# A graph attention layer on one core: ScalarE divides the accumulators, and GpSimd's DMA adds them to a copy of x

## The chip, the core and the metric

One core of a Trainium2 chip runs the whole layer. The metric is device time in microseconds (us). A core has TensorE for matmuls, VectorE and ScalarE for elementwise work, GpSimd (POOL in the profile) and SyncE (SP), each with an instruction queue of its own, run in order. They meet only at semaphores. SBUF is the working memory of 128 partitions, and PSUM holds what TensorE accumulates. Transfers to and from device memory run on 16 DMA engines, fed by SP's queue and by GpSimd's.

## What is computed

```python
def _L0_gnn_ref(h, adj, W_w, W_b, a):      # N = 8192, F = 256
    Wh = h @ W_w + W_b
    a1 = a[:F_OUT, 0]
    a2 = a[F_OUT:, 0]
    e = jax.nn.leaky_relu((Wh @ a1)[:, None] + (Wh @ a2)[None, :], negative_slope=ALPHA)
    attention = jnp.where(adj > 0, e, NEG)
    attention = jax.nn.softmax(attention, axis=1)
    h_prime = attention @ Wh
    return h_prime

h = jnp.maximum(_layernorm(x, axis=-1), 0.0)
x = x + _L0_gnn_ref(h, adj, L0_gnn_W_w, L0_gnn_W_b, L0_gnn_a)
return x
```

adj is an 8192 x 8192 matrix of int32 zeros and ones, 268 MB. The softmax is never normalised in place: the kernel carries a column of ones beside Wh, so that the matmul that sums the weighted rows sums the weights too, and divides by that sum at the end.

## The kernel before

**Tiling.** After a first phase (layer norm, Wh, exponentials; until about 150 us) the 8192 rows of the output are made in 8 super-rows of 1024 rows. A super-row's 1024 x 257 sums lie in the 8 accumulators `acc[:, m, :]`, all of PSUM. The 8192 columns of adj are taken in units of 256, 32 units to a super-row. Eight units make a chunk (number g), so four chunks make a super-row.

**A unit.** ScalarE's `product` (line 314) makes a row of factors for each of the unit's two column blocks into one of 4 slots of `Wt`. VectorE's `weights` (L490, the instruction at L496) applies the lower bound and the edges of adj. ScalarE's `high` (L326, L338) writes the f16 high part to `Et`, VectorE's `low` (L499, L503) the f16 remainder. TensorE then does 48 matmuls of 257 columns for the unit (L594): two blocks, eight accumulators, three partial products of the split operands. The slots tie the engines together: `high` of a unit waits until TensorE is through the unit four before it, and `product` until that unit's `low` is done.

**adj.** GpSimd's `load_adj` (L245, issue at L251) loads adj in sets of four DMAs that convert int32 to bytes, into 12 buffers. VectorE's `transpose` (L438, L445), called `turn`, turns one set per unit for the chunk that follows.

**The change of super-row.** TensorE's `last_units` (L622) takes units 30 and 31 together, one accumulator after the other, and raises `s_fin` for each. The next super-row's `first_units` (L597) takes units 0 and 1 together in the same way; each accumulator is opened by a matmul with a tiny operand (L605), which waits until that accumulator has been read (`s_ev`). So accumulator 0 can be read while the last ones are still summed. `super_row(0, True)` is written out, and the seven others are one loop on TensorE (`pe.Fori`, L641). All other engines' super-rows are written out.

**finish** (L512) reads the accumulators on VectorE, in two parts of four. It waits for `s_fin` and for x's rows (`s_xr`), takes four reciprocals of the sums of weights (L517), and for each accumulator multiplies by the reciprocal and adds x (L520), all in `xr`. Both parts stand in unit 2 of the new super-row's first chunk, with `weights` of unit 3 between them. SP stores each part of `xr` to the output (L203) when four have been read, and loads the next rows of x into `xr` (L200) once the store has landed. Ahead of these, SP loads the new row of q (L197) when the first product of a super-row is done.

ScalarE's order in a chunk is `high` of unit i+1, then `product` of unit i+4. VectorE's is `weights` of unit i+1, `low` of unit i, `turn` of i.

Of the kernel before, what the change touches and what calls it, by code (L numbers as in the profile page):

```python
# [9 lines left out]
ALU = mybir.AluOpType  # L10
# [17 lines left out]
def gat_layer(nc, x, adj, W_w, W_b, a, out):  # L28
# [8 lines left out]
    N, F = x.shape  # L37
# [4 lines left out]
    NS = N // R  # L42
    M = R // P
    H = M // 2
    NC = 4
    Y = NB // NC
    CW = Y // 4
    NI = Y // 2
# [20 lines left out]
    with ctx:  # L69
# [3 lines left out]
        def sem(name):  # L73
            return ctx.enter_context(nc.semaphore(name))
# [59 lines left out]
        s_rows = [sem(f"adj_loaded{k}") for k in range(R8)]  # L134
        s_qst = sem("q_stored")
        s_q = sem("q_loaded")
        s_xr = [sem(f"x_rows_loaded{k}") for k in range(2)]
        s_out = [sem(f"out_stored{k}") for k in range(2)]

        s_ident = sem("ident_step")  # L140
        s_wsq = sem("w_squares_in_partition")
# [41 lines left out]
        @block.sync  # L183
        def _(sp):
            for k in range(KF):
                sp.dma_start(Wx[:, k, 0:F], W_w[k * P:(k + 1) * P, :]).then_inc(s_par, 16)
            sp.dma_start(bias[:, 0:F], W_b.rearrange("(o f) -> o f", o=1).broadcast_to([P, F])).then_inc(s_par, 16)
            for k in range(2):
                sp.dma_start(a_row[:, k, :], a[k * F:(k + 1) * F, :].rearrange("f o -> o f").broadcast_to([P, F])).then_inc(s_par, 16)

            for k in range(NC):
                xk = x_in[:, k * Y:(k + 1) * Y, :].rearrange("p (w e) f -> p w (e f)", e=4)
                for q in range(NQ):
                    sp.dma_start(xk[QP * q:QP * (q + 1)], x_cols[q, k]).then_inc(s_x[k], 16)

            def load_q(s):
                sp.dma_start(q_bc[s % 2], q_dram.ap()[s:s + 1, :].broadcast_to([P, R])).then_inc(s_q, 16)  # L197

            def load_xr(s, half):
                sp.dma_start(xr[:, half], x_rows[s, half]).then_inc(s_xr[half], 16)  # L200

            def store(s, half):
                sp.dma_start(out_rows[s, half], xr[:, half]).then_inc(s_out[half], 16)  # L203

            sp.wait_ge(s_qn, 1)
            for q in range(NQ):
                sp.dma_start(q_store[q], q_j[QP * q:QP * (q + 1), :].rearrange("p (z e) -> p z e", e=4)).then_inc(s_qst, 16)
            sp.wait_ge(s_qst, 16 * NQ)
            load_q(0)
            sp.wait_ge(s_mean, 1)  # L210
            for s in range(NS):
                if s + 1 < NS:
                    sp.wait_ge(s_W, NK * s + 1)
                    load_q(s + 1)
                if s:
                    for half in range(2):
                        sp.wait_ge(s_ev, M * s - H * (1 - half))
                        store(s - 1, half)
                for half in range(2):
                    if s:  # L220
                        sp.wait_ge(s_out[half], 16 * s)
                    load_xr(s, half)
            for half in range(2):
                sp.wait_ge(s_ev, M * NS - H * (1 - half))
                store(NS - 1, half)
            for half in range(2):
                sp.wait_ge(s_out[half], 16 * NS)

        @block.gpsimd
        def _(pool):  # L230
            nc.gpsimd.memset(ident[:, :], 0.0).then_inc(s_ident, 1)
            pool.wait_ge(s_ident, 1)
            nc.gpsimd.affine_select(out=ident[:, :], in_=ident[:, :], compare_op=ALU.not_equal, fill=1.0, base=0,
                                    pattern=[[-1, P]], channel_multiplier=1).then_inc(s_ident, 1)
            pool.wait_ge(s_wsq, 1)
            nc.gpsimd.partition_all_reduce(sc[:, 1:2], sc[:, 0:1], P, RADD).then_inc(s_wsq_all, 1)

            def add_wh(b, k, first):
                pool.wait_ge(s_wh, b + 1)
                if first:  # L240
                    nc.gpsimd.tensor_copy(wh_sum[:, k, :], wh[:, b, :]).then_inc(s_sum, 1)
                else:
                    pool.wait_ge(s_sum, b - 1)
                    nc.gpsimd.tensor_tensor(wh_sum[:, k, :], wh_sum[:, k, :], wh[:, b, :], ALU.add).then_inc(s_sum, 1)  # L244
            def load_adj(n):  # L245

                if n >= R8:
                    pool.wait_ge(s_T, n - R8 + 1)
                s, k, m = n // NSET, n % NSET // SETS, n % SETS
                for q in range(NQ):  # L250
                    pool.dma_start(rows8[QP * q:QP * (q + 1), n % R8], adj_v[s, m, k, q]).then_inc(s_rows[n % R8], 16)  # L251

            for b in range(NB):
                add_wh(b, b % 2, b < 2)
                if b >= SETS and b % 4 == 0 and b // 4 - 2 < SETS:
                    load_adj(b // 4 - 2)
            pool.wait_ge(s_ext, 1)
            nc.gpsimd.partition_all_reduce(top[:, :], ext[:, :], P, RMAX).then_inc(s_top, 1)
            for n in range(SETS, NSET * NS):
                load_adj(n)  # L260

        @block.scalar
        def _(act):
# [50 lines left out]
            def product(g, i):  # L314

                s, k = g // NC, NI * (g % NC) + i
                if k == 0:
                    act.wait_ge(s_q, 16 * s + 16)
                before = NK * s + k - RING
                if before >= 0:  # L320
                    act.wait_ge(s_E, before + 1)
                for e in range(2):
                    ins = nc.scalar.mul(Wt[:, i % RING, e, :], q_bc[s % 2], r_j[:, 2 * k + e:2 * k + e + 1])  # L323
                ins.then_inc(s_W, 1)

            def high(g, i):  # L326
# [10 lines left out]
                at = 2 * (i % RING)  # L337
                nc.scalar.mul(Et[:, at:at + 2, 0, :], Wt[:, i % RING], SCALE).then_inc(s_H, 1)  # L338

            def x_high(k):  # L340
                for b in (2 * k, 2 * k + 1):
                    if b >= AHEAD:
                        act.wait_ge(s_X, b - AHEAD + 1)
                    nc.scalar.mul(X16[:, b, 0, 0:F1], wh_one[:, b, :], c_j[:, b:b + 1]).then_inc(s_xhi, 1)  # L344
# [7 lines left out]
            act.wait_ge(s_exp, 1)  # L352
            act.wait_ge(s_c, 1)
            x_high(0)
            act.wait_ge(s_sum, NB)
            for i in range(RING):
                product(0, i)
            high(0, 0)
            for g in range(NC * NS):
                for i in range(NI):  # L360
                    later, at = divmod(NI * g + i + RING, NI)
                    after, turn = divmod(NI * g + i + 1, NI)
                    if after < NC:
                        x_high(NI * after + turn)
                    if after < NC * NS:
                        high(after, turn)
                    if later < NC * NS:
                        product(later, at)

        @block.vector  # L370
        def _(dve):
# [137 lines left out]
                    nc.vector.scalar_tensor_tensor(out=X16[:, b, 1, 0:F1], in0=wh_one[:, b, :], scalar=c_j[:, b:b + 1],  # L509
                                                   in1=X16[:, b, 0, 0:F1], op0=ALU.mult, op1=ALU.subtract).then_inc(s_X, 1)  # L510

            def finish(s, half):  # L512

                lo = H * half
                dve.wait_ge(s_fin, M * s + (lo + H))
                dve.wait_ge(s_xr[half], 16 * s + 16)
                nc.vector.reciprocal(rden[:, lo:lo + H], acc[:, lo:lo + H, F]).then_inc(s_rden, 1)  # L517
                dve.wait_ge(s_rden, 2 * s + (half + 1))
                for m in range(lo, lo + H):
                    nc.vector.scalar_tensor_tensor(out=xr[:, half, m - lo, :], in0=acc[:, m, 0:F], scalar=rden[:, m:m + 1],  # L520
                                                   in1=xr[:, half, m - lo, :], op0=ALU.mult, op1=ALU.add).then_inc(s_ev, 1)

            def unit_low(g, i):
                if g < NC:
                    x_low(NI * g + i)
                low(g, i)

            def turn(g, m):

                if g + 1 < NC * NS:  # L530
                    transpose(g + 1, m)

            weights(0, 0)
            for g in range(NC * NS):
                start = g and g % NC == 0
                for i in range(NI):
                    if start and i == 2:
                        finish(g // NC - 1, 0)
                    if i + 1 < NI:
                        weights(g, i + 1)  # L540
                    elif g + 1 < NC * NS:
                        weights(g + 1, 0)
                    if start and i == 2:
                        finish(g // NC - 1, 1)
                    unit_low(g, i)
                    if i < NI - 1:
                        turn(g, i)
                    if i == NI - 2:
                        turn(g, i + 1)
            for half in range(2):  # L550
                finish(NS - 1, half)

        @block.tensor
        def _(pe):
# [108 lines left out]
```

## Time and profile before

| | us |
|---|---|
| median of 3 runs | 1593.36 (1593.07 to 1595.46) |
| the profiled execution, its own time | 1592.53 |
| its span, first to last instruction | 1590.7 |
| TensorE busy in the span | 1464.8 (92%) |
| VectorE busy | 1421.9 (89%) |
| ScalarE busy | 1116.6 (70%) |
| GpSimd busy | 592.6 (37%) |
| mean granted clock of TensorE | 0.970 |

The span is the stretch that the timelines cover; the execution's own time has 1.8 us more around it. A busy share is a mean over the first phase, eight super-rows, seven changes and a tail, and each of these can have another limit. So the views that matter are those of single stretches: the stage table (busy time of each engine, granted clock and DMA share of a stretch), the timeline of one change of super-row, and the list of waits, in which "issue" means that the engine waited for nothing that the profile shows. Changes are counted by the super-row that they lead into, from 1 to 7.

### The profile page before, as it was taken

The page shows a single profiled execution, that of the slowest core. Times are in us where ns is not written, and L with a number is a line of the kernel's source. Part 1 is how long each engine was busy: PE and PEld are TensorE (multiplying, and loading weights), DVE is VectorE, ACT ScalarE, POOL GpSimd, SP SyncE. Part 2 cuts the span into 40 slices and gives each one's busy share as a digit, 9 for nine tenths or more (in the row PEclk, how much of TensorE's full clock was granted, in tenths as well). Part 3 has the DMA queues.
Part 4 walks back from the last instruction along what each step waited for, and adds up shares of the span by engine and source line. Part 5 has one row for each costly group of instructions (what it writes and reads, how often), then busy time and mean ns, then how long its engine had stood idle before and what let it go on. Part 6 is the DMA issues. An engine that isn't in the chain of part 4 may idle for free.

```text
span 1590.7 us, 30593 instructions
## 1 busy us (share of the span) xinstructions
PE 1464.8 (92%) x12740; PEld 1266.0 (80%) x12740; DVE 1421.9 (89%) x1155; ACT 1116.6 (70%) x975; POOL 592.6 (37%) x1096
## 2 busy tenths in 40 slices
PE   3870999989999899999999999989999999989998
PEld 2750887768888788878888788878888888878887
DVE  4655999999999799979999799979999799979994
ACT  3655788868777687758776687758776677758771
POOL 0956333334444344333443344424443344424000
PEclk9995999999999999999999999999999999999999
DMA  9719766677777677776777677766777677767000
GB/s 193 79 10 132 55 43 46 48 94 67 54 52 64 91 52 52 67 95 46 53 53 70 83 56 51 65 92 48 53 54 75 80 51 55 51 87 53 2 1 28
DMA packets 170786, 99.36 MB, mean 62 GB/s; under 512 B 19472, under 2 KB 167568, under 8 KB 170640
## 3 DMA queue, kind: packets, MB, share of 16 engines
q0 software_dynamic: 147456, 67.17, 59.6%
q1 hardware_dynamic: 23184, 30.05, 7.0%
q8 instruction: 115, 1.88, 0.5%
q14 instruction: 31, 0.25, 0.1%
HBM read 290.06 MB, written 8.42 MB: 188 GB/s over the span
## 4 chain that ended last, share of the span: by engine, by line
PE 82%; DVE 11%; issue 3%; DMA 2%; ACT 1%; SPq 0%; DVEq 0%; POOL 0%; ACTq 0%; POOLq 0%
PE acc L594 77%; DVE work L503 4%; PE acc L570 3%; DVE work L496 3%; DVE X L509 1%; DMA work<-in_x 1%; PE acc L562 1%; DMA q_rows<-q_j 1%; DVE adj_cols L445 1%; PE acc L605 1%; ACT work L338 1%; DVE xr L396 1%; ACT work L323 1%; DMA work<-q_rows 0%; DVE xr L520 0%
## 5 line engine op out<-in xcount | busy, mean ns | idle before, releaser
L594 PE MATMUL acc<-X,work 128*128 128x257 f16 x12288 | 1387.9, 275 | 12.9 <-DVE work L503 12.9
L594 PEld LDWEIGHTS acc<-X,work 128*128 128x128 f16 x12288 | 1197.4, 98 | 195.3 <-DVE work L503 16.8
L251 POOL DMA_DIRECT2D adj_rows<-in_adj x1024 | 549.6, 545 | 819.6 <-DVE adj_cols L445 796.1
L338 ACT ACTIVATE work<-work 128x2048 f16<-128x2048 f32 x256 | 488.3, 1908 | 325.7 <-PE acc L594 276.7
L503 DVE SCALAR_TENSOR_TENSOR work<-work 128x2048 f16<-128x2048 f32 x256 | 584.8, 2284 | 64.3 <-ACT work L338 63.6
L496 DVE SCALAR_TENSOR_TENSOR work<-work,sigma,adj_cols 128x2048 f32<-128x2048 f32 x256 | 593.7, 2319 | 19.5 <-issue 16.3
L323 ACT ACTIVATE work<-work,r_j 128x1024 f32<-128x1024 f32 x256 | 278.4, 1135 | 24.9 <-DMA work<-q_rows 16.9
L323 ACT ACTIVATE work<-q_odd,r_j 128x1024 f32<-128x1024 f32 x256 | 278.9, 1136 | 12.1 <-DVE work L503 11.9
L445 DVE STREAM_TRANSPOSE adj_cols<-adj_rows 128x512 int32<-128x512 int32 x256 | 175.8, 697 | 0.0
L605 PE MATMUL acc<-mean_wh,tiny 128*128 128x257 f16 x64 | 19.4, 302 | 70.7 <-DVE work L503 58.9
L570 PE MATMUL acc<-q_odd,xr 128*128 128x258 f32 x256 | 69.1, 394 | 8.2 <-DVE X L414 8.2
L605 PEld LDWEIGHTS acc<-mean_wh,tiny 128*128 128x128 bf16 x64 | 6.7, 104 | 74.1 <-issue 72.7
L414 DVE TENSOR_TENSOR X<-acc,q_odd 128x258 f32<-128x258 f32 (+1 forms) x64 | 26.8, 423 | 34.6 <-PE acc L570 32.4
L570 PEld LDWEIGHTS acc<-q_odd,xr 128*128 128x128 f32 x256 | 45.1, 196 | 13.2 <-DVE X L414 8.9
L344 ACT ACTIVATE X<-X,c_j 128x257 f16<-128x257 f32 x64 | 29.1, 504 | 30.9 <-DVE X L509 29.1
L562 PE MATMUL acc<-q_odd,xr 128*128 128x128 f32 x128 | 25.3, 282 | 27.3 <-ACT xr L280 27.3
L244 POOL TENSOR_TENSOR xr<-xr,X 128x256 f32<-128x256 f32 x62 | 41.1, 683 | 20.3 <-DVE X L414 20.1
L562 PEld LDWEIGHTS acc<-q_odd,xr 128*128 128x128 f32 x128 | 18.5, 146 | 34.6 <-issue 27.9
L280 ACT ACTIVATE xr<-work,xr 128x256 f32 (+1 forms) x64 | 38.3, 600 | 6.0 <-issue 5.2
L287 ACT COPY xr<-acc 128x256 f32<-128x256 f32 x64 | 23.6, 370 | 16.7 <-PE acc L562 12.3
L509 DVE SCALAR_TENSOR_TENSOR X<-X,c_j 128x257 f16<-128x257 f32 x64 | 28.0, 479 | 0.0
L520 DVE SCALAR_TENSOR_TENSOR xr<-acc,rden,xr 128x256 f32<-128x256 f32 x64 | 26.6, 478 | 0.6
(60 smaller groups left out, 53.7 us busy)
## 6 DMA issues: line engine op xcount, KB each, us to landing
adj_rows<-in_adj POOLq DMA_DIRECT2D x1024, 64.0 KB, 3.7
work<-in_x SPq DMA_DIRECT2D x16, 512.0 KB, 22.0
xr<-in_x SPq DMA_DIRECT2D x16, 512.0 KB, 6.1
out<-xr SPq DMA_DIRECT2D x16, 512.0 KB, 4.1
work<-q_rows SPq DMA_DIRECT2D x4, 512.0 KB, 5.7
q_odd<-q_rows SPq DMA_DIRECT2D x4, 512.0 KB, 5.5
q_odd<-in_L_gnn_W_w SPq DMA_DIRECT2D x2, 128.0 KB, 2.1
xr<-in_L_gnn_a SPq DMA_DIRECT2D x2, 128.0 KB, 5.8
```

The lines of the kernel that those rows point to most:

```text
L244: nc.gpsimd.tensor_tensor(wh_sum[:, k, :], wh_sum[:, k, :], wh[:, b, :], ALU.add).then_inc(s_sum, 1)
L251: pool.dma_start(rows8[QP * q:QP * (q + 1), n % R8], adj_v[s, m, k, q]).then_inc(s_rows[n % R8], 16)
L323: ins = nc.scalar.mul(Wt[:, i % RING, e, :], q_bc[s % 2], r_j[:, 2 * k + e:2 * k + e + 1])
L338: nc.scalar.mul(Et[:, at:at + 2, 0, :], Wt[:, i % RING], SCALE).then_inc(s_H, 1)
L445: nc.vector.transpose(rows.rearrange("p w (q r) -> p q w r", q=SQ), rows8[:, n % R8].bitcast(I32).rearrange("p q (w c) -> p q w c", w=CW)) ...
L496: nc.vector.scalar_tensor_tensor(out=slot, in0=slot, scalar=sigma[:, 0:1], in1=edges, op0=ALU.max, op1=ALU.min).then_inc(s_M, 1)
L503: nc.vector.scalar_tensor_tensor(out=Et[:, at:at + 2, 1, :], in0=Wt[:, i % RING], scalar=SCALE, in1=Et[:, at:at + 2, 0, :], op0=ALU.mult, ...
L509: nc.vector.scalar_tensor_tensor(out=X16[:, b, 1, 0:F1], in0=wh_one[:, b, :], scalar=c_j[:, b:b + 1], in1=X16[:, b, 0, 0:F1], op0=ALU.mult ...
L562: ins = nc.tensor.transpose(ps_hT[k][:, c * P:(c + 1) * P], h[:, k, c * P:(c + 1) * P], ident)
L570: ins = nc.tensor.matmul(ps_wh[k][:, 0:F2], hT[:, k, c * P:(c + 1) * P], Wx[:, c, :], start=(c == 0), stop=(c == KF - 1))
L594: return nc.tensor.matmul(acc[:, m, 0:F1], Et[:, 2 * (k % RING) + e, 1 if n == 2 else 0, m * P:(m + 1) * P], X16[:, 2 * k + e, 1 if n == 1 ...
L605: nc.tensor.matmul(acc[:, m, 0:F1], tiny[:, :], mean[:, 0:F1], start=True, stop=False)
```

## The change

x no longer passes through `xr`. At each super-row SP copies x's rows straight to the output in device memory (`copy_x`), right after the load of q, and waits for the copies. VectorE keeps only the reciprocals. ScalarE multiplies each accumulator by its reciprocal into `xr` (`scale`), and GpSimd's queue adds `xr` to the output by a DMA with `accum_op` (`add_out`), after the loads of a certain set of adj, or after all of them for the last super-row.

The order at a change of super-row is new on both elementwise engines. ScalarE: `product` 5, both parts of `scale`, `high` 2, `high` 3, `product` 6. VectorE (`chunk_after_last`): `weights` 3 before `turn` 1, then the first reciprocals, `weights` 4, the second reciprocals, `weights` 5, and only then `low` 2. TensorE's code is the same as before.

```diff
@@ sync @@
-            def load_xr(s, half):
-                sp.dma_start(xr[:, half], x_rows[s, half]).then_inc(s_xr[half], 16)
-
-            def store(s, half):
-                sp.dma_start(out_rows[s, half], xr[:, half]).then_inc(s_out[half], 16)
+            def copy_x(s, half):
+                sp.dma_start(out_rows[s, half], x_rows[s, half]).then_inc(s_copy, 16)
...
-                if s:
-                    for half in range(2):
-                        sp.wait_ge(s_ev, M * s - H * (1 - half))
-                        store(s - 1, half)
                 for half in range(2):
-                    if s:
-                        sp.wait_ge(s_out[half], 16 * s)
-                    load_xr(s, half)
-            for half in range(2):
-                sp.wait_ge(s_ev, M * NS - H * (1 - half))
-                store(NS - 1, half)
-            for half in range(2):
-                sp.wait_ge(s_out[half], 16 * NS)
+                    copy_x(s, half)
+                sp.wait_ge(s_copy, 16 * 2 * (s + 1))
@@ gpsimd @@
+            def add_out(s, half):
+
+                pool.wait_ge(s_copy, 16 * 2 * (s + 1))
+                pool.wait_ge(s_ev, M * s + H * (half + 1))
+                pool.dma_start(out_rows[s, half], xr[:, half], accum_op=ALU.add).then_inc(s_out[half], 16)
+
             for n in range(SETS, NSET * NS):
                 load_adj(n)
+                if n > NSET and n % NSET == 2 * SETS + 6:
+                    for half in range(2):
+                        add_out(n // NSET - 1, half)
+            for half in range(2):
+                add_out(NS - 1, half)
+            for half in range(2):
+                pool.wait_ge(s_out[half], 16 * NS)
@@ scalar @@
+            def scale(s, half):
+
+                if s:
+                    act.wait_ge(s_out[half], 16 * s)
+                act.wait_ge(s_rden, 2 * s + (half + 1))
+                for m in range(H * half, H * half + H):
+                    nc.scalar.mul(xr[:, half, m - H * half, :], acc[:, m, 0:F], rden[:, m:m + 1]).then_inc(s_ev, 1)
+
+            def between_rows(g):
+
+                product(g, 5)
+                for half in range(2):
+                    scale(g // NC - 1, half)
+                high(g, 2)
+
@@ scalar, the loop over units @@
+                    if g and g % NC == 0 and i == 1:
+                        between_rows(g)
+                    if g and g % NC == 0 and i in (1, 2):
+                        if i == 2:
+                            high(g, 3)
+                            product(g, 6)
+                        continue
...
+            for half in range(2):
+                scale(NS - 1, half)
@@ vector @@
-            def finish(s, half):
+            def reciprocals(s, half):
 
                 lo = H * half
                 dve.wait_ge(s_fin, M * s + (lo + H))
-                dve.wait_ge(s_xr[half], 16 * s + 16)
                 nc.vector.reciprocal(rden[:, lo:lo + H], acc[:, lo:lo + H, F]).then_inc(s_rden, 1)
-                dve.wait_ge(s_rden, 2 * s + (half + 1))
-                for m in range(lo, lo + H):
-                    nc.vector.scalar_tensor_tensor(out=xr[:, half, m - lo, :], in0=acc[:, m, 0:F], scalar=rden[:, m:m + 1],
-                                                   in1=xr[:, half, m - lo, :], op0=ALU.mult, op1=ALU.add).then_inc(s_ev, 1)
...
+            def chunk_after_last(g):
+
+
+                weights(g, 1)
+                low(g, 0)
+                turn(g, 0)
+                weights(g, 2)
+                low(g, 1)
+                weights(g, 3)
+                turn(g, 1)
+                reciprocals(g // NC - 1, 0)
+                weights(g, 4)
+                reciprocals(g // NC - 1, 1)
+                weights(g, 5)
+                low(g, 2)
+                turn(g, 2)
+                low(g, 3)
+                weights(g, 6)
+                turn(g, 3)
+                low(g, 4)
+                turn(g, 4)
+                weights(g, 7)
+                low(g, 5)
+                turn(g, 5)
+                low(g, 6)
+                turn(g, 6)
+                turn(g, 7)
+                weights(g + 1, 0)
+                low(g, 7)
```

The other chunks keep the old order, written as a function of its own (`chunk`).

## Rows read from the trace of the kernel before

**Rows 1.** The page's busy times, shares of the span and instruction counts.

```profile
PE 1464.8 (92%) x12740; PEld 1266.0 (80%) x12740; DVE 1421.9 (89%) x1155; ACT 1116.6 (70%) x975; POOL 592.6 (37%) x1096
```

**Rows 2.** Stage table, super-row 3 past its change: us, busy per engine (count), clock, DMA.

```profile
714.00:874.66 160.66, 160.66 (x1453) 140.34 (x1450) 154.59 (x95) 120.60 (x90) 64.33 (x120) 1.00 0.71 54
```

**Rows 3.** Stage table: gaps before and stretches after the changes, with the sums of six.

```profile
697.30:701.07 3.77, 0.01 (x2) 0.01 (x1) 3.57 (x6) 3.67 (x3) 0.00 (x0) 0.81 0.63 188
...
1407.39:1412.42 5.03, 0.01 (x1) 0.00 (x1) 4.82 (x8) 4.93 (x4) 0.00 (x0) 0.72 0.74 211
sum 25.47, PE 0.03 PEld 0.04 DVE 24.01 ACT 24.62 POOL 0.00; mean PE 0.00 PEld 0.01 DVE 4.00 ACT 4.10 POOL 0.00
...
701.07:706.40 5.33, 5.33 (x25) 3.73 (x26) 5.33 (x4) 4.20 (x4) 2.16 (x4) 0.50 0.96 242
...
sum 28.74, PE 28.73 PEld 20.52 DVE 28.74 ACT 21.70 POOL 12.56; mean PE 4.79 PEld 3.42 DVE 4.79 ACT 3.62 POOL 2.09
```

**Rows 4.** List of waits: who waited for whom, us in total, times, longest.

```profile
PEld acc L605 <- issue: 72.7, 7, 45.6
...
PE acc L605 <- DVE work L503: 58.9, 4, 45.2
```

**Rows 5.** Timeline of change 3, all engines: start, duration, engine, line, tiles, [idle before <-releaser].

```profile
688.73 2.29 DVE L503 SCALAR_TENSOR_TENSOR work<-work 128x2048 f16<-128x2048 f32 x1 [0.17 <-ACT work L338]
...
690.94 0.70 DVE L445 STREAM_TRANSPOSE adj_cols<-adj_rows 128x512 int32<-128x512 int32 x1
691.94 2.14 POOL L251 DMA_DIRECT2D adj_rows<-in_adj  x4 [3.17 <-DVE adj_cols L445]
...
692.25 1.66 DVE L520 SCALAR_TENSOR_TENSOR xr<-acc,rden,xr 128x256 f32<-128x256 f32 x4
...
699.34 2.29 DVE L503 SCALAR_TENSOR_TENSOR work<-work 128x2048 f16<-128x2048 f32 x1
...
701.07 0.39 PE L605 MATMUL acc<-mean_wh,tiny 128*128 128x257 f16 x1 [3.77 <-issue]
...
715.46 1.91 ACT L338 ACTIVATE work<-work 128x2048 f16<-128x2048 f32 x1 [10.19 <-PE acc L594]
...
717.40 2.29 DVE L503 SCALAR_TENSOR_TENSOR work<-work 128x2048 f16<-128x2048 f32 x1 [7.86 <-ACT work L338]
```

**Rows 6.** Timeline of TensorE at change 1, where super-row 0's straight code ends.

```profile
349.25 0.27 PE L605 MATMUL acc<-mean_wh,tiny 128*128 128x257 f16 x1
```

**Rows 7.** DMA queues in 4.5 us around change 3, then change 1: packets, MB, share.

```profile
q0 software_dynamic: 258, 0.12, 38.2%
q1 hardware_dynamic: 518, 0.52, 35.1%
q8 instruction: 2, 0.03, 3.1%
...
q0 software_dynamic: 461, 0.21, 77.0%
q1 hardware_dynamic: 222, 0.23, 15.9%
```

**Rows 8.** A copy out of the accumulators (ns min/median/max), and the page's adj queue.

```profile
L287 ACT COPY xr<-acc x64: 350/372/373, 28.0 to 108.3; 128x256 f32<-128x256 f32 x64
...
q0 software_dynamic: 147456, 67.17, 59.6%
```

**Rows 9.** The page's groups for adj: DMA issue and transpose; then landing times of line 251.

```profile
L251 POOL DMA_DIRECT2D adj_rows<-in_adj x1024 | 549.6, 545 | 819.6 <-DVE adj_cols L445 796.1
...
L445 DVE STREAM_TRANSPOSE adj_cols<-adj_rows 128x512 int32<-128x512 int32 x256 | 175.8, 697 | 0.0
...
DMA to landing us min/median/max: 2.8/3.7/17.6
```

**Rows 10.** The tail: timeline of VectorE's last divisions, and the store's line.

```profile
1585.59 1.66 DVE L520 SCALAR_TENSOR_TENSOR xr<-acc,rden,xr 128x256 f32<-128x256 f32 x4
...
L203 SPq DMA_DIRECT2D out<-xr x16: 377/383/384, 348.2 to 1587.3; - x16
```

More of the change, by code:

```diff
@@ L136, in gat_layer @@
         s_q = sem("q_loaded")
-        s_xr = [sem(f"x_rows_loaded{k}") for k in range(2)]
-        s_out = [sem(f"out_stored{k}") for k in range(2)]
+        s_copy = sem("x_copied_to_out")
+        s_out = [sem(f"out_added{k}") for k in range(2)]
         s_ident = sem("ident_step")
@@ L531, in turn, with chunk @@
                     transpose(g + 1, m)
+            def chunk(g):
+                for i in range(NI - 1):
+                    weights(g, i + 1)
+                    unit_low(g, i)
+                    turn(g, i)
+                turn(g, NI - 1)
+                if g + 1 < NC * NS:
+                    weights(g + 1, 0)
+                unit_low(g, NI - 1)
+            def chunk_after_last(g):
[23 more added lines that the diff above has]
+                turn(g, 7)
+                weights(g + 1, 0)
+                low(g, 7)
             weights(0, 0)
             for g in range(NC * NS):
[L535 to L549, printed above, removed]
+                if g and g % NC == 0:
+                    chunk_after_last(g)
+                else:
+                    chunk(g)
             for half in range(2):
-                finish(NS - 1, half)
+                reciprocals(NS - 1, half)
         @block.tensor
```

## The prediction, made before the changed kernel had run

> **What bounds the kernel now.** I read the busy shares first [rows 1]. TensorE leads with 92%, VectorE has 89%, and such averages don't say which of the two a super-row waits for. The stage table answers that [rows 2]: in the middle of a super-row TensorE is busy for all of 160.66 us, at the full clock (1.00, the 2.4 GHz level), with 1453 matmuls of 160.66/1453 = 0.1106 us. VectorE has 6 us of idle time there. So within a super-row the matmuls set the pace, and time can come only from the changes of super-row, from super-row 0 and from the tail.
>
> At six of the seven changes TensorE stands still, 25.47 us in all, from 3.77 to 5.03 us each; afterwards it runs at about half clock (0.50 is the 1.2 GHz level) for some 5 us [rows 3]. Those six stretches hold 147 matmuls (18 to 26 each) in 28.74 us, which at 0.1106 us would be 16.3 us. The slow clock after the stop thus costs 12.5 us, and the six changes cost 38.0 us together. Whether this edit can reach any of that depends on what TensorE stands waiting for. The list of waits is in two minds [rows 4]: the weight loads of line 605 wait for "issue" (72.7 us in 7, of which 45.6 belong to the start), while half of the matmuls are put down to VectorE's line 503.
>
> The timeline of change 3 decides it [rows 5]. The last matmuls end at 697.30, where its gap begins [rows 3]. `first_units` needs units 0 and 1 split (the second `low` ended at 688.73 + 2.29 = 691.02) and one accumulator read (the first division of 692.25 to 693.9). Both are there over 3 us before TensorE is free. The `low` that runs in the gap (699.34 to 701.63) is that of unit 2, since its `high` waited for the end of the super-row; TensorE restarts at 701.07, before this `low` ends. Where the list names line 503, the two only happened to coincide. VectorE, ScalarE and the stores release nothing here.
>
> What sets the six changes apart from the first? The first leads from straight code into the loop, the other six jump back to the loop's head. At change 1 the matmuls go on without a gap [rows 6], although VectorE makes the same divisions there. And around each of the six a 4.5 us window holds two packets on the instruction queue, around change 1 none ([rows 7] has two of the seven windows). So I take the gap for the loop's jump: code is loaded, and TensorE waits for it. The Trainium skill's page "Runtime: NRT & Kernel Launch" (section Instruction fetch mechanics) says that a taken branch to code outside the loaded window stalls the engine until it has been fetched. By that rule the 38.0 us stay; without it they could be VectorE's and would be on offer. The trace agrees with the rule, by the two packets and the gapless change 1.
>
> **The change, part by part.**
>
> *VectorE.* At each change 8 divisions go; four last 1.66 us [rows 5], so VectorE gets 3.3 us free. It has no use for it: a little later it sits idle for 7.86 us before a `low`, as `high` of unit 4 needs TensorE to be through units 0 and 1 (done at about 715.4: the `high` starts at 715.46) [rows 5]. The saved time makes that idle stretch longer. Worth 0.
>
> *ScalarE's and VectorE's new order,* laid on change 3. `low` 1 ends at 691.0; weights 3 to 693.3, transpose to 694.0, first reciprocals to 694.2. ScalarE makes product 5, then four divisions; the nearest row is a copy out of the accumulators of the same 128x256 shape, 0.372 us [rows 8], so 1.5 us, ending about 695.8. The second reciprocals wait for 697.3 and end at 697.5. Behind them in ScalarE's queue are four divisions (to about 699.1), then `high` 2 (1.91 us, to 701.0), then VectorE's `low` 2 (2.29 us), which ends at 703.3 instead of 701.63. TensorE needs unit 2 at 715.4. The delay of 1.7 us has 12 us of cover; even with no gap and no slow clock (6.4 us less) 5.7 us would be left. Accumulator 0 is read at about 694.7 (needed at 697.3), accumulator 4 at 698.0 (needed no earlier than 697.3 + 4 x 1.44 = 703.1). Worth 0.
>
> *Queues.* SP copies x right behind the load of q, some 27 us before a super-row ends, and then waits for the copy; behind that wait stands only the next load of q, which waits for the next super-row anyway. GpSimd's adds stand behind the load that transpose 2 lets go, so the scaling is done when they are reached; the later loads of adj wait for the two issues, 1.1 us (two at 0.545) to 4.3 us (by packets, below). GpSimd is idle for 796 us waiting for transposes, loads run 12 buffers ahead, and no transpose ever waited for one (0.0 idle) [rows 9]. Worth 0.
>
> *The gap.* The change leaves the loop alone but alters the traffic that the fetch meets. In a window around change 3 the stores' queue has 518 packets and 35.1%, that of adj 38.2% [rows 7]. The stores leave; in their place the loads behind transpose 1 go out 2.3 us later, as weights 3 now comes first, and so move further into the gap. I know no row with the one and without the other. The bounds are the shortest and the longest of the six gaps against the mean of 4.25: 6 x (3.77 - 4.25) = -2.9 and 6 x (5.03 - 4.25) = +4.7. With one load more and one less I take 0.
>
> *The tail.* Here every step is exposed. Before: TensorE ends, reciprocals, divisions from 1585.59 to 1587.25, the last store issued at 1587.3 [rows 10], end of the span at 1590.7, so 3.4 us from issue to end. After: four divisions on ScalarE take 1.5 instead of 1.66 us; GpSimd sees a semaphore about 0.30 us after the transpose that sets it ended (691.64 to 691.94 [rows 5]), where SP took 0.05 us. Together +0.1 us. The add itself has no row. An adj load of 64 KB is 128 packets of data, 8 per DMA engine; it takes 2.8 us at least, 0.545 us of it issue [rows 8, 9]. A packet of that queue takes 0.596 x 1590.7 x 16/147456 = 0.103 us [rows 8], so 0.8 us are data and 2.0 us the rest. The add has 512 packets of 1 KB, 32 per engine. Each reads two operands of 1 KB, as much as an adj packet reads of int32 (2 KB), and so I take 0.103 us: 3.3 us. Its issue lies between 0.5 us and four times that, 2.2 us; I add half of the extra, 0.8 us. That gives 2.0 + 0.8 + 3.3 = 6.1 us against 3.4, so +2.7, and +2.8 with the 0.1. Lower bound: packets as quick as those of the store, 0.351 x 4.5 x 16/518 = 0.049 us [rows 7], 1.6 us of data and no extra issue: 3.6 us, +0.3 in all. Upper bound: twice my price per packet and all of the extra issue, 2.0 + 1.6 + 6.6 = 10.2 us, +6.9. The Trainium skill's "Collectives: The Full Stack" (Why ReduceScatter is half of AllGather) says that an adding DMA runs at half the rate of a copy, since it reads two sources. By it the data would take an estimated 2 x 1.6 = 3.2 us, 0.1 us less than by the adj row; no run here shows an add yet.
>
> Sum: 0 + 0 + 0 + 0 + 2.8 us, so 1592.5 becomes 1595.3 for the profiled execution. That lies 0.8 us under the median of the runs shown, 1593.4, and so I forecast 1596.2 for the median.
>
> **The rivals.**
>
> *VectorE holds the gap after all.* Then 38.0 us go, and 1593.4 - 38.0 + 2.8 = 1558. For it: three of six matmul waits name line 503, and twice the restart falls on the end of a `low`. Against it: the restart of change 3 ahead of that end, and change 1. Chance 0.07.
>
> *The add at the end costs its upper bound.* If adding packets take 0.2 us, the tail gives +6.9, 1600.3: slower. It decides as soon as the last add takes 6.5 us from issue to landing (3.4 + 3.2 - 0.1). For it: two reads and a write to the same memory, and descriptors made in software. Against it: the queue is otherwise empty then. Chance 0.2.
>
> *The fetch meets other traffic.* Gaps all like the longest: +4.7 + 2.8, 1600.9, chance 0.08. All like the shortest: -2.9 + 2.8, 1593.3, chance 0.12, of which a third goes further, to gaps below any seen, and ends faster.
>
> **How the numbers follow.** A measurement of this kernel can tell some 0.2% (3.2 us) from no change. The forecast has a chance of 0.53; at +2.8 it lies just inside that bound, so 0.36 of it counts as no change and 0.17 as slower. With the rivals: faster 0.07 + 0.04 = 0.11; no change 0.36 + 0.08 + 0.02 (of the dear add) = 0.46; slower 0.17 + 0.18 + 0.08 = 0.43. The range goes from 1591 (short gaps and a cheap add, 1593.4 - 2.9 + 0.3) to 1602 (dear add, or long gaps, with half a microsecond each of the rest); it leaves out the first rival and both dear ends at once.
>
> **What would show it.** Right: six gaps of about 4.3 us before line 605 with two instruction packets each, matmuls of 0.1106 us elsewhere, VectorE's idle stretch after the change 3 to 4 us longer than 7.86, `low` 2 ending after the restart without TensorE waiting for it, and a last add of about 6 us. Wrong: gaps that shrink by 1 us or more, a wait of TensorE for line 503 or for ScalarE's divisions, a transpose that waits for an adj load behind the adds, or a tail of another length.

## The result, and the profile after

| | before | after |
|---|---|---|
| median, us (10 runs each) | 1594.12 | 1589.67 |
| ratio, 95% interval | | 0.9967 (0.9956 to 0.9979) |
| the profiled execution | 1592.53 | 1588.18 |
| its span | 1590.7 | 1586.4 |
| first opening matmul (line 605, now 655) of super-row 0 | 157.8 | 161.6 |
| super-rows 1 to 7, from change 1 to the last matmul | 1236.1 | 1218.8 |
| tail, from the last matmul to the span's end | 5.3 | 15.4 |

The change is faster by 0.33%, some 5 us by the means of the ten runs (the medians of the table differ by 4.5 us), where I had forecast 2.8 us slower and a range from 1591 to 1602. Two large pieces lie behind the small sum: 17.3 us less in the super-rows, 10.0 us more in the tail. The remaining 2.9 us, that change 1 comes later, belong to the first phase and super-row 0. The trace of before started them earlier than all others here; the traces of the experiments on the kernel before, whose first phase is the same code, have their first opening matmul at 161.0 to 162.1 us too.

The changed kernel's stage table, as in [rows 2, 3]: a stretch inside super-row 3, two of the six gaps with the sum of all, two of the stretches behind them with their sum. Columns are us, busy time of each engine with its count, granted clock, DMA share, GB/s.

```profile
711.00:871.40 160.40, 160.40 (x1451) 140.00 (x1448) 153.53 (x91) 123.25 (x96) 64.66 (x121) 1.00 0.77 65
...
523.14:525.82 2.68, 0.00 (x0) 0.01 (x1) 2.43 (x2) 2.37 (x5) 0.00 (x0) 1.00 0.71 54
...
871.40:874.45 3.05, 0.01 (x1) 0.00 (x1) 2.43 (x2) 2.73 (x5) 0.00 (x0) 1.00 0.64 50
...
sum 17.28, PE 0.02 PEld 0.03 DVE 14.58 ACT 15.37 POOL 0.00; mean PE 0.00 PEld 0.00 DVE 2.43 ACT 2.56 POOL 0.00
...
525.82:528.60 2.78, 2.78 (x25) 2.31 (x26) 1.75 (x1) 2.78 (x2) 0.00 (x0) 1.00 0.02 6
...
874.45:879.00 4.55, 4.55 (x27) 3.40 (x28) 3.88 (x3) 3.99 (x4) 0.67 (x2) 0.62 0.02 4
```

Inside a super-row nothing has moved: 160.40/1451 = 0.1105 us for a matmul, TensorE always busy. The gaps have gone from 25.47 to 17.28 us, and not one reaches the shortest of before. Behind four of the six TensorE now keeps the full clock. Measured from the first opening matmul of a change to the third, against the 2.88 us of two undisturbed groups, the stretches behind the gaps lose 4.7 us where they lost 13.8. Together 8.2 + 9.1 = 17.3 us: all that the super-rows gain lies at these six places.

The timeline of change 3 in the changed kernel, the counterpart of [rows 5]: start, duration, engine, line, tiles, and in brackets the idle time ahead and what ended it.

```profile
690.49 2.35 DVE L521 SCALAR_TENSOR_TENSOR work<-work,sigma,adj_cols 128x2048 f32<-128x2048 f32 x1
...
692.76 0.70 DVE L470 STREAM_TRANSPOSE adj_cols<-adj_rows 128x512 int32<-128x512 int32 x1
...
693.62 1.57 ACT L347 ACTIVATE xr<-acc,rden 128x256 f32<-128x256 f32 x4 [0.82 <-DVE rden L541]
693.76 2.15 POOL L238 DMA_DIRECT2D adj_rows<-in_adj  x4 [5.42 <-DVE adj_cols L470]
...
697.18 1.57 ACT L347 ACTIVATE xr<-acc,rden 128x256 f32<-128x256 f32 x4 [1.98 <-DVE rden L541]
698.62 3.73 ACT L339 ACTIVATE work<-work 128x2048 f16<-128x2048 f32 x2
...
699.86 0.28 PE L655 MATMUL acc<-mean_wh,tiny 128*128 128x257 f16 x1 [3.00 <-issue]
...
700.58 2.29 DVE L528 SCALAR_TENSOR_TENSOR work<-work 128x2048 f16<-128x2048 f32 x1 [1.25 <-ACT work L339]
...
705.93 2.67 POOL L251 DMA_DIRECT2D out<-xr  x2
...
714.15 2.29 DVE L528 SCALAR_TENSOR_TENSOR work<-work 128x2048 f16<-128x2048 f32 x1 [5.61 <-ACT work L339]
```

The matmuls end at 696.86. TensorE restarts at 699.86, again for "issue"; `low` of unit 2 starts only at 700.58 and has nothing to do with it. What differs from before ahead of the restart is the traffic: no store by SP, and the four loads of adj go out at 693.76, 3.1 us ahead of the end, where before they went out at 691.94, 5.4 us ahead. The adds come at 705.93, when TensorE is long under way.

### The profile page after: what moved, and what is told of

Its sections match the earlier page's. It is cut to its first block, busy times and chain, and to the rows that moved or that the text cites. A ratio compares the mean times of both kernels' runs of the same rounds, so it can differ in the third digit from the quotient of the medians.

```text
span 1586.4 us, 30614 instructions
## 1 busy us (share of the span) xinstructions
PE 1456.0 (92%) x12740; PEld 1260.6 (79%) x12740; DVE 1399.2 (88%) x1091; ACT 1134.7 (72%) x1039; POOL 616.3 (39%) x1112
## 4 chain that ended last, share of the span: by engine, by line
PE 81%; DVE 11%; issue 3%; DMA 2%; ACT 2%; SPq 0%; POOL 0%; DVEq 0%; ACTq 0%; POOLq 0%
PE acc L644 76%; DVE work L528 4%; PE acc L620 4%; DVE work L521 3%; DVE X L534 1%; DMA work<-in_x 1%; PE acc L612 1%; DMA q_rows<-q_j 1%; DVE adj_cols L470 1%; ACT xr L347 1%; DVE xr L421 1%; PE acc L655 1%; ACT work L324 1%; DMA work<-q_rows 0%; DVE xr L427 0%
## 5 line engine op out<-in xcount | busy, mean ns | idle before, releaser
L644 PE MATMUL acc<-X,work 128*128 128x257 f16 x12288 | 1376.7, 273 | 13.9 <-DVE work L528 12.9
L251 POOL DMA_DIRECT2D out<-xr x16 | 21.3, 1580 | 120.3 <-ACT xr L347 115.7
L347 ACT ACTIVATE xr<-acc,rden 128x256 f32<-128x256 f32 x64 | 25.1, 475 | 36.5 <-DVE rden L541 36.5
L612 PE MATMUL acc<-q_odd,xr 128*128 128x128 f32 x128 | 25.5, 284 | 27.3 <-ACT xr L281 27.3
```

The source lines that it names most:

```text
L347: nc.scalar.mul(xr[:, half, m - H * half, :], acc[:, m, 0:F], rden[:, m:m + 1]).then_inc(s_ev, 1)
L612: ins = nc.tensor.transpose(ps_hT[k][:, c * P:(c + 1) * P], h[:, k, c * P:(c + 1) * P], ident)
L644: return nc.tensor.matmul(acc[:, m, 0:F1], Et[:, 2 * (k % RING) + e, 1 if n == 2 else 0, m * P:(m + 1) * P], X16[:, 2 * k + e, 1 if n == 1 ...
```

## Experiments

Two theories. **S**: SP's stores cross the code fetch behind TensorE's jump, and their absence shortens it. **A**: the loads behind transpose 1 cross it, and `weights` of unit 3 ahead of that transpose lets the code go first. A rival to both is that there is no fetch, and an engine's earlier result lets TensorE go.

### Each timing alone, in the kernel before

```diff
 b_store_late: SP, at each change
+                    sp.wait_ge(s_E, NK * s + 4)
                     for half in range(2):
                         sp.wait_ge(s_ev, M * s - H * (1 - half))
                         store(s - 1, half)
 b_turn_late: VectorE, in unit 2 of a chunk behind a change, after weights of unit 3
                     if start and i == 2:
+                        turn(g, 1)
                         finish(g // NC - 1, 1)
...
-                    if i < NI - 1:
+                    if i < NI - 1 and not (start and i == 1):
                         turn(g, i)
 b_both_late: both of these
```

> The kernel before, with only SP's two stores at a change (and the loads of x behind them) held until low of unit 3 is done, some 10 us after the matmuls end. Theory S (the stores cross the code fetch of TensorE's jump): the six gaps fall from a mean of 4.25 us to about 2.9 us as in the changed kernel, the slow clock behind them mostly goes, and the time falls by about 16 us, ratio 0.990. Theory A (the loads of adj behind transpose 1 cross the fetch): these loads are where they were, so gaps of 4.0 to 4.3 us and a ratio within 0.998 to 1.002.

> The kernel before, with only transpose 1 moved behind weights 3, so that its loads of adj go out 4 to 5 us later and the fetch can start ahead of them. Theory A: gaps of about 2.9 us and a ratio of about 0.990. Theory S: the stores are where they were, so gaps of 4.0 to 4.3 us and a ratio within 0.998 to 1.002.

> The kernel before with both timings changed and nothing else: stores held until low of unit 3, transpose 1 behind weights 3. VectorE still divides, x still goes through SBUF, SP still stores. If the gain of the changed kernel comes from what the fetch meets alone, this has all of it without the long tail: gaps of 2.3 to 2.9 us and a ratio of 0.990 to 0.992, as the changed kernel with the old tail (0.990). If the work taken from VectorE counts, it stays at 0.994 or above.

| kernel | ratio to before, 95% interval | median, us | six gaps, mean | lost behind them, sum | tail |
|---|---|---|---|---|---|
| before | 1 | 1593.1 to 1594.0 by job | 4.25 | 13.8 | 5.3 |
| b_store_late | 0.9937 (0.9915 to 0.9958) | 1585.31 | 3.42 | 11.8 | 5.3 |
| b_turn_late | 0.9974 (0.9962 to 0.9986) | 1590.23 | 2.54 | 12.3 | 5.3 |
| b_both_late | 0.9908 (0.9891 to 0.9925) | 1578.39 | 2.31 | 7.8 | 5.3 |

(Ratio and median are of all runs, gaps and tail of one profiled execution each.) Neither theory alone is right, since either timing alone shortens the gaps and gains something, and neither gains the 1% that it was to bring. Both together gain 0.92%, 14.7 us, near to the sum of 0.63% and 0.26%. (With the stores the edit holds back the loads of x that follow them; what each is worth is not told apart.) In `b_both_late` VectorE still divides, x still passes through SBUF and SP still stores. So none of the gain at the changes needs ScalarE's divisions, the adding DMA or the time taken off VectorE.

How much each gives is less sure than that it gives something. The profiled execution of `b_turn_late` was the quickest of its ten (1582.55 us), that of `b_store_late` the slowest of its four (1589.16 us), so the gaps of these two rows can't be set against each other. The list of TensorE's waits shows where `b_turn_late` loses again:

```profile
PE acc L606 <- DVE xr L520: 15.2, 6, 2.8
...
PE acc L595 <- issue: 6.7, 6, 1.7
```

The six gaps (put down to a division here, again by coincidence) have 15.2 us, but six more stops inside the next groups cost 6.7 us: the loads of adj, moved by 5 us, now run beside the third code packet, which is through 5.3 to 5.9 us after the end of the matmuls where the changed kernel has it at 4.0 to 4.7 us, and each of the six stops ends 1.2 to 1.6 us after that packet.

### The same in the changed kernel, the other way round

```diff
 a_turn_early: VectorE, chunk_after_last
+                turn(g, 1)
                 weights(g, 3)
-                turn(g, 1)
 a_stores: SP, ahead of copy_x (ScalarE's scale also waits for s_scr)
+                if s:
+                    for half in range(2):
+                        sp.wait_ge(s_ev, M * s - H * (1 - half))
+                        sp.dma_start(scratch[s - 1, half], xr[:, half]).then_inc(s_scr, 16)
+                    sp.wait_ge(s_scr, 32 * s)
 a_quiet: GpSimd, load_adj
+                if n > NSET and n % NSET == 2 * SETS + 5:
+                    pool.wait_ge(s_E, NK * (n // NSET) + 3)
```

> The changed kernel, with only transpose 1 put back ahead of weights 3, so that its loads of adj go out 2.4 us earlier, as in the kernel before. Theory A: the gaps go back from 2.9 us to about 4.2 us, the slow clock returns, and the ratio to the kernel before rises from 0.9967 to about 1.006. Theory S: gaps stay at about 2.9 us, ratio about 0.997.

> The changed kernel with additional stores of both parts of xr by SP to a scratch tensor, at the times at which the kernel before stores to the output; the copies of x follow them, as the loads of x did. Theory S: gaps go back to about 4.2 us and the ratio to about 1.006. Theory A: gaps stay at about 2.9 us, ratio about 0.997. If both count, both this kernel and the one with the early transpose lie between, gaps of 3.3 to 3.8 us.

> The changed kernel, with the loads of adj behind transpose 1 held until low of unit 2 is done, so that neither stores nor loads run while TensorE fetches code. Theory (any data packets ahead of the code lengthen the gap; stores and loads add up): gaps below the 2.9 us of the changed kernel, about 2.3 us, 4 to 6 us less than the changed kernel, ratio 0.993. Rival (2.9 us is the fetch itself): gaps and time as in the changed kernel, 0.9967.

| kernel | ratio to before, 95% interval | median, us | six gaps, mean | lost behind them, sum | tail |
|---|---|---|---|---|---|
| changed kernel | 0.9967 (0.9956 to 0.9979) | 1589.67 | 2.88 | 4.7 | 15.4 |
| a_turn_early | 1.0008 (0.9993 to 1.0022) | 1595.26 | 3.23 | 9.0 | 15.3 |
| a_stores | 1.0015 (1.0002 to 1.0029) | 1595.69 | 3.32 | 9.9 | 15.5 |
| a_quiet | 0.9934 (0.9917 to 0.9951) | 1582.94 | 2.53 | 8.1 | 15.6 |

Either piece of traffic put back costs 0.41% or 0.48%, and the gaps come to 3.2 or 3.3 us, just under and at the lower end of what was expected if both count. (In `a_stores` one gap of 4.71 us makes most of the difference; the five others have a mean of 3.0. With the stores it also moves the copies of x, which there come behind them.) Taking the last piece away as well (`a_quiet`, no store and no load of adj until the restart) gains another 0.33%: 2.9 us was not yet the fetch by itself. Its profiled execution was the slowest of its four (1588.99 us), so its gaps and the loss behind them are likely longer than in the other three.

Where the code packets go shows in the DMA queues at change 4, in the kernel before from 4 to 1 us ahead of the end of its matmuls (874.66):

```profile
DMA packets 444, 0.21 MB, mean 71 GB/s; under 512 B 43, under 2 KB 444, under 8 KB 444
...
q0 software_dynamic: 432, 0.20, 101.3%
q1 hardware_dynamic: 12, 0.01, 1.5%
```

and in the changed kernel from 3 to 2 us ahead of that end (871.40):

```profile
DMA packets 1, 0.02 MB, mean 16 GB/s; under 512 B 0, under 2 KB 0, under 8 KB 0
...
q8 instruction: 1, 0.02, 6.3%
```

In the changed kernel the first code packet starts while nothing else is there, 2.1 to 2.3 us ahead of the end at all six changes; the first packets of adj follow at 1.9 us. In the kernel before the engines are full of adj at that time; the first packet of code starts only in the last 0.5 us ahead of the end at four changes of six, and 1.0 and 1.8 us ahead at the two others.

The second code packet leads further. By the packets' recorded starts and lengths TensorE restarts 1.6 to 1.8 us after this packet has ended, at all twelve such changes of the two kernels, whatever the gap. (In the eight other kernels with the jump this holds for 41 gaps of 48; the seven others have 1.9 to 2.4 us.) It ends 2.1 to 3.3 us after the matmuls in the kernel before, 0.9 to 1.4 us after them in the changed kernel, and 0.5 to 1.0 us after them in `a_quiet`. In the changed kernel it starts 2.1 to 2.7 us behind the first, among the loads of adj; in `a_quiet`, with nothing beside it, 0.3 to 1.2 us behind.

### No jump

```diff
-            with pe.Fori(1, NS) as s:
+            for s in range(1, NS):
                 super_row(s, False)
```

> The kernel before, with TensorE's loop over super-rows 1 to 7 written out, so that it makes no jump; nothing else differs. If the gaps are the fetch of code behind the jump, all six vanish with the slow clock behind them, 25.5 + 13.8 = 39 us by the trace of before: some 1555 us, ratio 0.975 to 0.978. If an engine or a store held TensorE there (rival), gaps of 3.8 us and more stay and the time is within 0.3% of before.

Measured: 1554.82 us, 0.9765 (0.9749 to 0.9782). The stage table from before change 1 to the last matmul:

```profile
349.00:1547.00 1198.00, 1198.00 (x10831) 1047.33 (x10828) 1150.87 (x732) 885.02 (x660) 435.40 (x812) 1.00 0.68 61
```

Seven changes, and TensorE is busy for all of 1198.00 us at the full clock, though stores, loads and divisions run as in the kernel before. Code packets come here too, one of 16 KB about every 14 us, and none of them stops TensorE. That settles what the six stops are: the cost of jumping back to the loop's head, and of the slow clock behind it. What the other engines do at a change is covered.

The same on the changed kernel, with the last super-row finished as in the kernel before (next experiment):

> The changed kernel with TensorE's loop written out and the last super-row finished in the old way. Without a jump the traffic at a change should no longer matter, and VectorE's freed time has no use: the same time as the kernel before with the loop written out, ratio 0.975 to 0.978. If the new order or the freed time is worth something once the gaps are gone, it is below 0.975; if ScalarE's longer chain at a change then comes late, above 0.978.

1556.31 us, 0.9770 (0.9754 to 0.9787): no better than the kernel before with the loop written out. VectorE's busy time from 353 to 1548 us falls to 1128.65, and TensorE's stretch does not change (it is taken from behind change 1, where TensorE waits 0.6 us for ScalarE's first division; at the six other changes it waits for nothing):

```profile
353.00:1548.00 1195.00, 1195.00 (x10804) 1044.86 (x10803) 1128.65 (x674) 896.97 (x713) 454.31 (x825) 1.00 0.69 60
```

### The tail

```diff
 a_tail: the last super-row only
 SP      + sp.dma_start(xr[:, half], x_rows[NS - 1, half]).then_inc(s_xr[half], 16)
 VectorE + nc.vector.scalar_tensor_tensor(out=xr[:, half, m - lo, :], in0=acc[:, m, 0:F], scalar=rden[:, m:m + 1],
                                          in1=xr[:, half, m - lo, :], op0=ALU.mult, op1=ALU.add).then_inc(s_ev, 1)
 SP      + sp.dma_start(out_rows[NS - 1, half], xr[:, half]).then_inc(s_last, 16)
 GpSimd  - add_out(NS - 1, half)
 GpSimd  - pool.wait_ge(s_out[half], 16 * NS)
 ScalarE - scale(NS - 1, half)
...
 a_wait_on_sp: the last waits
 GpSimd  - pool.wait_ge(s_out[half], 16 * NS)
 SP      + sp.wait_ge(s_out[half], 16 * NS)
```

> The changed kernel, with the last super-row finished as in the kernel before (x loaded into xr, divided and added by VectorE, stored by SP); super-rows 0 to 6 still go by the adding DMA. The tail after the last matmul falls from 15.4 to 5.3 us, and the gaps stay at about 2.9 us: ratio 0.990 to 0.991. Were the adds inside the super-rows a cost as well, nothing of it would go here.

> The changed kernel, with the two last waits for the adds on SP instead of GpSimd. The tail of 15.4 us is 3.1 us to the issue, 5.9 us until the add's semaphore, and 6.4 us of GpSimd's own end behind that. If GpSimd's end has a fixed length of about 6 us, it now runs beside the landing and the tail falls by about 5 us, ratio 0.9935. If GpSimd's end itself waits for the add to land and then takes 6 us, the tail stays at 15 us, ratio 0.997.

`a_tail`: 1576.86 us, 0.9900 (0.9884 to 0.9917), tail 5.4 us. The adds inside the super-rows cost nothing that shows, as `b_both_late` without them has 0.9908. Finishing the last super-row by ScalarE's division and GpSimd's add costs 0.67%, about 10.7 us. `a_wait_on_sp`: 1585.85 us, 0.9959 (0.9947 to 0.9972), tail 13.2 us, between the two cases. The timeline of the changed kernel's tail, which answers to [rows 10]:

```profile
1569.73 1.27 PE L644 MATMUL acc<-X,work 128*128 128x257 f16 x10
...
1571.04 0.18 DVE L541 RECIPROCAL rden<-acc 128x4 f32<-128x4 f32 x1 [5.12 <-PE acc L644]
1571.31 1.57 ACT L347 ACTIVATE xr<-acc,rden 128x256 f32<-128x256 f32 x4 [3.73 <-DVE rden L541]
1574.07 1.30 POOL L251 DMA_DIRECT2D out<-xr  x1 [4.61 <-issue]
```

and, from the view of the add's line (251), its 16 issues, and how long they took to land:

```profile
L251 POOL DMA_DIRECT2D out<-xr x16: 1301/1385/1906, 362.7 to 1574.1; - x16
...
DMA to landing us min/median/max: 5.7/7.7/9.8
```

The divisions end at 1572.88 and GpSimd issues at 1574.07, 1.2 us later. The add has landed some 5.9 us after that (GpSimd passes its wait for it at 1579.97), and then comes what I had no term for: the trace records a closing instruction of GpSimd from 1580.21 that lasts 5.95 us, and the span ends at 1586.4. In the kernel before the same instruction ran from 1468.2, 8.1 us long, while TensorE had 117 us to go. With the wait on SP it starts right at the last issue (1571.78) and ends 9.9 us later, 4.0 us after SP has seen the add land (1577.7). In the kernel before it ended at 1476.3, 4.1 us after the last packet of adj (1472.2). So it can start beside a transfer, but where the transfer was still under way it ended some 4 us after it was through, and behind GpSimd's own wait it took another 6 us. Each of the two rests on one or two traces.

## Why the prediction was wrong

*Right: what bounds the kernel.* Inside a super-row the pace is that of the matmuls, and the six gaps are the loop's jump. `b_unroll` removes them, and its 0.9765 is 37.4 us of 1593.2, against the 38.0 us that I had put on the table. The Trainium skill's "Runtime: NRT & Kernel Launch" (Instruction fetch mechanics) has it that a taken branch out of the loaded window stalls an engine until its code has come. These runs agree: six stops of 3.8 to 5.0 us with the jump, none without it, and a restart that follows the second code packet by 1.6 to 1.8 us.

*Right: the worth of VectorE's and ScalarE's work.* It is nil, as `a_unroll_tail` against `b_unroll` and `b_both_late` (0.9908) against `a_tail` (0.9900) show. The schedule laid on change 3 held: `low` 2 was to end 6.0 us after the matmuls, and ended 700.58 + 2.29 - 696.86 = 6.0 us after. No transpose waited for an adj load. Two details missed. VectorE's idle stretch did not grow by 3 to 4 us from 7.86 but fell to 5.61, since TensorE came through units 0 and 1 sooner (2.8 us, counted from the end of the super-row) and the new order puts `weights` 6, 2.3 us, ahead of that wait. And at change 1, which I had not laid out, TensorE waits 0.40 us for ScalarE's first division: VectorE is late there, and `weights` 3 now comes ahead of the reciprocals.

*Wrong: the gap.* The step is "With one load more and one less I take 0", and the bounds taken from the six gaps. I had weighed the two shifts of traffic against each other as if loads that go out later met more of the fetch. In fact they had held up its first packet, and now they come behind it; the stores went as well, so both shifts help. The bounds were worth nothing, as all six gaps of before had the same stores and the same loads in them: their spread says how much a gap varies in that traffic, not what it is without it. And I let the slow clock stand at 12.5 us whatever the gap did. In the trace the gaps gave 8.2 us and the stretches behind them 9.1; by the runs, `a_tail` against before, it is 1.0%, 15.9 us. What came out is thus the case to which I had given a chance of 0.04, gaps below any seen.

*Wrong: the tail.* Forecast +2.8, range +0.3 to +6.9; +10.0 in the trace, +10.7 by the runs. The mis-sized term is not the add: 6.1 us from issue to landing were forecast and some 5.9 measured, its issue 1.3 us as I had it (0.5 + 0.8). Missing were GpSimd's end behind the last transfer, 6.4 us, and its late start, 1.2 us after the divisions where I had 0.30 from its waits between loads. The 3.4 us of a store were SP's, which has no such end.

By the runs the sum was off by 8 us (+2.8 forecast, -5 measured), with two terms wrong in opposite directions: the gap, taken as 0, by 16 us and the tail by 8. That they partly cancelled is luck.

The Trainium skill's "DMA: Bandwidth & Descriptors" (Queues, rings and completion order) says that each DMA engine takes turns between its queues, a whole packet of one before the next, and that such a packet typically holds about 9 to 17 descriptors. If what the profile counts as a packet were such a packet, an estimate of the wait of a code packet would be one of each other queue, 0.1 us of adj and 0.05 us of a store. If what it counts were descriptors, a load of adj would have 147456/1024/16 = 9 of them on each engine, and an estimate of the wait behind these would be 9 x 0.103 = 0.9 us [rows 8, 9]. The mean gaps moved by 0.2 to 1.7 us with either piece of traffic, so the second reading comes nearer, but no run here tells the two apart.

What held a code packet back so long stays open. Open too is when the clock falls: gaps of 2.7 to 3.1 us were followed by the full clock in four cases of six in the changed kernel and by 0.62 and 0.65 in the other two, so the length of the gap alone does not decide it.

## What to carry to other kernels

When an engine waits for "issue" once per loop iteration and not in the pass that was written out, look for packets on the instruction queue in that gap; writing the loop out was worth 2.35% here, seven times the change, and where that can't be done, keep transfers out of the microseconds in which the code is fetched (0.92% in `b_both_late`, by one wait added and one call moved). When six cases share a cause, their spread is no bound for what happens without it. And at a kernel's end, count what the engine of the last transfer does behind it: GpSimd's own end took 6.4 us here after it had seen the add land, while with SP's store the span ended 0.4 us after SP had seen it land. No run issues the same transfer from both.

## What the hardware showed unexpectedly

- TensorE restarts 1.6 to 1.8 us after its second code packet behind the jump has ended, at twelve changes of twelve in the kernel before and the changed one. The stores or four loads of adj beside the fetch lengthen the mean stop by 0.2 to 1.7 us in the profiled executions, by what else is there; with both moved away the six stops fall from 25.5 to 13.9 us and what TensorE loses behind them from 13.8 to 7.8 us (`b_both_late`).
- The adding DMA of 512 KB costs GpSimd 1.30 to 1.91 us to issue and lands 5.7 to 9.8 us after; its packets take 0.12 us of a DMA engine (1056 packets are 29.4% of 16 engines in the last 26.4 us), over twice those of a plain store, 0.049 us [rows 7].
- GpSimd's closing instruction ended 4.1 and 4.0 us after its last transfer was through (the kernel before, `a_wait_on_sp`), and took another 5.95 us where it came behind a wait for that transfer (the changed kernel).
